# The q, k and v products of an attention stage: ordered by the step that reads them, and dealt out at an even load

### What is the reference?

```python
x_norm = _layernorm(x, ln1_w, ln1_b)
qkv = x_norm @ qkv_w.T + qkv_b
q, k, v = ...                       # [heads, tokens, 64]
kk = look_around(k)                 # windows e-1, e, e+1
vv = look_around(v)
sim = jnp.einsum('bnid,bnjd->bnij', q, kk)
attn = jax.nn.softmax(jnp.where(valid, sim, neg), axis=-1)
out = jnp.einsum('bnij,bnjd->bnid', attn, vv)
x = x + (attn_out @ proj_w.T + proj_b)
```

### What was edited?

Each unit gets a latest step (a little ahead of the one that reads it), an earliest step (from which its place in the ring buffers is free) and a cost. Units are sorted by the latest step. Those with a latest step below 0 are done ahead of the loop: the eight K units of group 0, Q of blocks 0 to 2 and the first V half of tiles 0 to 2, 14 units in place of 24, in the order K0, Q0, K1 to K7, Q1, V, V, V, Q2. The other ten of group 0 go into the loop. There a unit is emitted when its latest step is reached or while the load spent stays below an even share for 116 steps, counting the other work of TensorE. The norms of group 1 that are left over follow in steps 0 to 6; the others start at steps 10, 44 and 78 instead of 0, 16 and 48.

```diff
     def group_units(g):
+        t0, t1 = 4 * g, min(4 * g + 4, NT_EXT)
+        q0 = max(1, t0)
+        us = []
+        for m in range(8):
+            us.append((max(0, 8 * (t0 - 2) + m) - 3, 8 * (t0 - 10) + 1,
+                       (t1 - t0) / 4, lambda m=m: qk_unit(g, "K", m)))
+            us.append((8 * (q0 - 1) + m - 3, 8 * (t0 - 6) + 1,
+                       (min(17, t1) - q0) / 4, lambda m=m: qk_unit(g, "Q", m)))
+        for e in range(t0, t1):
+            for n in range(2):
+                us.append((max(0, 8 * (e - 2)) + 4 * n - 2, 8 * (e - 7) + 2, 1.0,
+                           lambda e=e, n=n: v_unit(e, n)))
+        return sorted(us, key=lambda u: u[0])
...
-    us = group_units(0)
-    us = us[0:8] + us[16:24] + us[8:16]
-    for i, u in enumerate(us):
-        ev = u()
-        ev()
-        for f in todo[:1]:
-            f()
-        todo = todo[1:]
-    for f in todo:
-        f()
+    units = [(*u, g) for g in range(5) for u in group_units(g)]
+    while units[0][0] < 0:
+        units.pop(0)[3]()()
+        todo.pop(0)()
...
-    wins = {0: (1, 2, 14), 16: (2, 3, 30), 48: (3, 4, 30), 80: (4, None, 30)}
+    lnwin = {10: (2, 28), 44: (3, 28), 78: (4, 24)}
+    lnq, lnleft = todo, 7
+    FULL, CORE = 1.75, 1.35
+    extra = {2: 0.6, 3: 2.1, 4: 3.1, 6: 0.6}
+    spent = 0.0
+    share = (sum(u[2] for u in units) * FULL + 16 * sum(extra.values())) / 116
...
-        nu = -(-len(queue) // max(1, left))
-        for _ in range(min(nu, 2)):
-            if queue:
-                ...
-                evs.append(queue.pop(0)())
+        spent += extra.get(p % 8, 0.0)
+        while units and (units[0][0] <= p or (
+                spent + units[0][2] * FULL <= share * (p + 1) + 0.9
+                and units[0][1] <= p and units[0][4] in ready)):
+            ...
+            dl, rel, cost, u, g = units.pop(0)
+            evs.append(u())
+            spent += cost * FULL
+            T_qkvdone = (ES["tensor"], ES["tensor"].n)
```

More of the change, by code:

```diff
@@ L982, in build_program @@
         tail[123 + 2 * q] = lambda q=q: fold_unit(q)
+    ready = {0}
     s_pair(0)
     softmax_pair(0)
-    queue = []
-    lnq = []
-    wins = {0: (1, 2, 14), 16: (2, 3, 30), 48: (3, 4, 30), 80: (4, None, 30)}
-    left = 1
-    first_q = 0
-    for p in range(0, NP + 6):
[L991 to L1000, removed]
+    lnwin = {10: (2, 28), 44: (3, 28), 78: (4, 24)}
[4 more added lines that the diff above has]
+    share = (sum(u[2] for u in units) * FULL + 16 * sum(extra.values())) / 116
+    T_qkvdone = None
+    for p in range(0, NP + 6):
+        if p in lnwin:
+            g, lnleft = lnwin[p]
+            assert not lnq and all(u[4] > g - 2 for u in units)
+            lnq = [f for e in range(4 * g, min(4 * g + 4, NT_EXT))
+                   for f in ln_parts(e) + [lambda e=e: ln_unit(e)()]]
         if p + 1 < NP:
@@ L1028, in build_program @@
         if 113 <= p < 119:
-            assert not queue and not lnq
+            assert not lnq
             q = p - 113
@@ L1048, in build_program @@
             fill((p - 104) // 2)
-        nu = -(-len(queue) // max(1, left))
-        for _ in range(min(nu, 2)):
-            if queue:
[L1052 to L1055, removed]
-                evs.append(queue.pop(0)())
-                T_qkvdone = (ES["tensor"], ES["tensor"].n)
+        spent += extra.get(p % 8, 0.0)
+        while units and (units[0][0] <= p or (
+                spent + units[0][2] * FULL <= share * (p + 1) + 0.9
+                and units[0][1] <= p and units[0][4] in ready)):
+            if len(evs) == 2:
+                for ev in evs:
+                    ev()
+                evs = []
+            dl, rel, cost, u, g = units.pop(0)
+            assert rel <= p and dl >= p and g in ready, (p, dl, rel, g)
+            evs.append(u())
+            spent += cost * FULL
+            T_qkvdone = (ES["tensor"], ES["tensor"].n)
         for ev in evs:
@@ L1062, in build_program @@
             lnq.pop(0)()
-        left -= 1
+            ready |= {g for g in range(5)
+                      if all(e in T_tr for e in range(4 * g, min(4 * g + 4, NT_EXT)))}
         lnleft -= 1
```

### What did one profiled run look like?

One profiled execution on the slowest core, in us unless ns is written; L12 is line 12 of the kernel. 1 busy time (PEld: TensorE's weight loads), 2 busy tenths in 40 slices (PEclk: granted clock), 3 DMA queues, 4 the chain that ended last, 5 costly groups with the idle time before them and its releaser, 6 DMA issues.

```text
span 1398.7 us, 24162 instructions; the slowest of 8 cores (1380.3 to 1398.7 us)
## 1 busy us (share of the span) xinstructions
PE 1164.6 (83%) x8733; PEld 688.2 (49%) x8733; DVE 668.6 (48%) x1275; ACT 483.5 (35%) x1098; POOL 286.5 (20%) x347
## 2 busy tenths in 40 slices
PE   2268988897997887769999998989999984889992
PEld 0134444454454544436666666655666642444551
DVE  1565576777656566652245353525354342322231
ACT  0124454555555554312222322222322331323330
POOL 3211110010100000101022221212212332545431
PEclk9569999998999996779999999999999997999997
DMA  9999723437457567989655474736441996878764
GB/s 163 179 199 152 162 77 91 106 106 119 79 93 121 90 124 158 267 193 219 160 167 115 114 135 93 167 60 166 62 140 38 303 304 179 139 136 153 134 121 82
DMA packets 88043, 198.16 MB, mean 142 GB/s; under 512 B 9760, under 2 KB 42816, under 8 KB 83824
## 3 DMA queue, kind: packets, MB, share of 16 engines
q0 software_dynamic: 57120, 86.20, 41.8%
q1 hardware_dynamic: 29344, 108.00, 23.6%
q10 hardware_dynamic: 1456, 2.36, 0.6%
HBM read 190.60 MB, written 94.23 MB: 204 GB/s over the span
## 4 chain that ended last, share of the span: by engine, by line
PE 54%; DMA 19%; DVE 11%; issue 6%; ACT 5%; POOL 2%; SPq 1%; another core or an unknown queue 0%; DVEq 0%; ACTq 0%; POOLq 0%
PE bank L242 18%; PE pair L242 13%; PE bank L1124 9%; DMA y<-arena 8%; DMA arena<-s_x 5%; PE bank L1395 5%; PE bank L250 3%; DMA arena<-s_w 3%; DMA arena<-wmod 3%; ACT arena L598 2%; DVE arena L594 2%; PE pair L570 1%; PE pair L1350 1%; PE bank L620 1%; SPq L235 1%
## 5 line engine op out<-in xcount | busy, mean ns | idle before, releaser
L242 PE MATMUL pair<-arena 128*128 128x256 bf16 (+1 forms) x2560 | 346.6, 282 | 8.4 <-SPq L205 4.3
L242 PE MATMUL bank<-arena 128*128 128x512 bf16 (+5 forms) x1392 | 286.2, 354 | 32.8 <-ACT arena L518 8.5
L242 PEld LDWEIGHTS pair<-arena 128*128 128x128 bf16 x2560 | 246.7, 99 | 99.3 <-issue 20.9
L1124 PE MATMUL bank<-arena 128*128 128x512 bf16 x1024 | 267.0, 381 | 5.0 <-DVE arena L1143 3.1
L1114 ACT ACTIVATE arena<-pair,fc1b_fm 128x256 bf16<-128x256 f32 x256 | 121.3, 474 | 341.4 <-PE pair L242 339.5
L598 ACT ACTIVATE arena<-pair,arena 128x384 bf16<-128x384 f32 x256 | 146.5, 578 | 176.2 <-DVE arena L594 149.6
L242 PEld LDWEIGHTS bank<-arena 128*128 128x128 bf16 (+1 forms) x1392 | 116.5, 102 | 170.1 <-issue 80.5
L250 PE MATMUL bank<-ident_bf,arena 128*128 128x128 bf16 x1056 | 95.5, 238 | 73.6 <-DVE arena L472 18.2
L1124 PEld LDWEIGHTS bank<-arena 128*128 128x128 bf16 x1024 | 100.5, 98 | 76.9 <-issue 12.3
L250 PEld LDWEIGHTS bank<-ident_bf,arena 128*128 128x128 bf16 x1056 | 75.0, 106 | 109.2 <-issue 94.7
L594 DVE TENSOR_REDUCE arena<-pair 128x2 f32<-128x768 f32 x128 | 121.9, 953 | 7.2 <-PE pair L582 3.3
(11 more groups left out here) (146 smaller groups left out, 1145.2 us busy)
## 6 DMA issues: line engine op xcount, KB each, us to landing
arena<-s_w SPq DMA_DIRECT2D x32, 1024.0 KB, 24.8
arena<-x_ext SPq DMA_DIRECT2D x34, 512.0 KB, 7.7
s_w<-w_in POOLq DMA_DIRECT2D x16, 1024.0 KB, 12.7
arena<-wmod POOLq DMA_DIRECT2D x16, 512.0 KB, 10.9
s_w<-wfc1T POOLq DMA_DIRECT2D x8, 1024.0 KB, 17.0
s_w<-wfc2T POOLq DMA_DIRECT2D x8, 1024.0 KB, 23.2
s_h<-arena SPq DMA_DIRECT2D x16, 512.0 KB, 5.9
arena<-s_h SPq DMA_DIRECT2D x16, 512.0 KB, 9.2
```

Of the source, the lines that this page charges most:

```text
L242: fn = (lambda e, l=l, r=r, i=i: e.matmul(out, l, r, start=(i == 0), stop=(i == n - 1)))
L1124: T_2[mu] = run("tensor", lambda e, lt=lt, n=n, b=b: e.matmul(bf(b)[:, :], tT[mu % 4][:, ts(lt, 128)], wf2[:, m, ts(n, 512)], start=(m == ...
```

### What were the times without the change?

| | us |
|---|---|
| time, median of 3 | 1410.17 |
| the profiled execution's own time | 1400.23 |
| its span on the slowest core | 1398.7 |
| TensorE busy (PE) | 1164.6 (83%) |
| VectorE busy (DVE) | 668.6 (48%) |
| ScalarE busy (ACT) | 483.5 (35%) |
| GpSimd busy (POOL) | 286.5 (20%) |
| units of group 0, ahead of the loop | about 88 to 131 |
| the attention loop | 132 to about 624 |

### What was predicted before the run?

TensorE bounds the part ahead of the loop; each loop step takes the longer of TensorE's work and the softmax chain. Start 10 us earlier, loop 15 us shorter, 2 us lost: predicted 1387 us, 8 times in 10 between 1363 and 1409.

### What happened to the run time?

Change in run time: -0.44%.

| | before | after | ratio |
|---|---|---|---|
| median of 20 runs each | 1412.39 us | 1406.47 us | 0.9956 (0.9938 to 0.9974) |
| both again, on a second chip | 1402.57 us (27 runs) | 1390.58 us (10 runs) | 0.9916 (0.9887 to 0.9945) |

What follows compares the result with a forecast made beforehand.

Steps and rivals of the forecast that it cites:

- the loop 15 us shorter: Loop up to about step 113: 423 us by interpolation against 418 us, less 20 us, leaves it 15 us shorter.
- The start: Ahead of the loop: ten units taken out, worth 15 us, less 5 us for Q0's wait, start the loop 10 us earlier.
- 5 us off for Q0: Ahead of the loop: Q0, now second, waits for VectorE to scale the weights, estimated at 5 us.
- The 20 us for the loaded steps: In the loop: keeping units off the loaded steps takes 0.15 to 0.2 us more off each, 20 us.
- prices for a first and a second unit: In a loop step: a unit costs 1.1 us when one is added, 2.6 us when a second is.
- The first term: Loop, 113 steps: about 91 units at 1.1 us on top of 2.86 make 423 us; the old order took 418 us.
- nearly no double and no empty steps: Loop ahead of step 113: the old order has 12 double and some 29 empty steps, the new nearly none of either.
- room for half a unit or more at no cost: Empty loop step, 2.86 us: bound by the softmax chain, while TensorE could do half a unit or more in it.
- the 15 us forecast: In the loop: the ten moved units, worth 8.75 full ones, bring it the same 15 us of matmuls.
- 2 us had been put there: Last 15 steps, behind the load VectorE's norm waits for: weights come free later, 2 us lost.

### Why was the prediction wrong?

The direction was right and the size was not: 23 us were forecast, 6 us measured (12 us on the second chip). A unit, below, is eight accumulating matmuls of q, k or v, counted by width; a second unit is one that stands in a step beside another; the mean core is the mean span of the 8 cores.

**The main cause.** What the change gains is the earlier start of the loop, and little else. On the second chip the loop starts at 117.2 us in place of 134.2 us. It then takes 413.7 us up to step 112 in place of 409.7 us, so 4.0 of the 17.0 us go back, and 12.7 us are left where the FFN starts, beside 12 us in the time. The forecast wanted the loop 15 us shorter; that part never came.

**The start: 10 us forecast, 16 to 17 us measured.** The forecast took 5 us off for Q0, which follows the folding of Q and needs its scaled weights. It waited 0.60 us. The 5 us were too much, and the miss was in the change's favour.

**The 20 us for the loaded steps: the step that failed.** The forecast's loop is a sum of two terms. By prices for a first and a second unit the new order should take 423 us where the old one took 418 us, 5 us more, since it has the moved units to do as well. Then 20 us were taken off, 0.15 to 0.2 us a step, because units no longer stand in the steps that are loaded already, those with a projection above all. The first term came out: the loop got 2.5 us (first chip) and 4.0 us (second) longer. The 20 us are what is missing. The test of them is the kernel with all of group 0 done ahead of the loop as before and only the even load in it: 3 full units are left in the steps with a projection, where the old order has 20.5, and steps 0 to 112 took 412.3 us against 409.7 us, 2.6 us more and not 20 less. With the new head in both, going from the old crowded order (22 units in those steps) to the even load (9 units) saved 421.3 - 413.7 = 7.6 us, and this has the gain from fewer crowded steps at the start in it. The even load's loss lies at least in part in steps with three units, of 10.1 and 9.8 us, which the rule makes when it pays out the share that has grown while no unit could be given. With the share taken over 104 steps in place of 116 this got out of hand: ten units in one step, 22.16 us, and a kernel slower by 2.1%.

**That the first term came out is luck.** The forecast read 2.86 us for a step with no unit, 4.0 us with one and 6.6 us with two from three stretches of 20 us, and so 1.1 us for a first unit and 2.6 us for a second. Those stretches differed in more than units: the one with single units also had a part of a layer norm in each step, and that with double units was the start of the loop with two parts a step and its waits. Eight steps that differ in one thing at a time give 0.65 us for a first unit (27.64 against 22.43 us), 0.44 us for a part of a norm (31.19 against 27.64 us), and 1.46 or 1.91 us for a second unit (42.90 against 31.19 us, 43.97 against 28.72 us). Put to the old order (72 first units, 10 second ones), the forecast's own prices give 428 us, 10 us above what it took, so with the same prices on both sides the even order would have come out 5 us ahead. It was also assumed that the new order has nearly no double and no empty steps. It has 15.5 units beyond the first of their step (the old one 10, not 12) and 34 empty steps of 113 (the old one 31). Making it more even would not have helped as it was tried: with 4.75 such units and 25 empty steps the loop took 414.4 us, against 413.7 us.

**What double steps can give.** Doing two of the four groups two units a step, 20 more second units, made the loop 23.4 us longer, 1.2 us for each. Ten second units turned into first ones would save 8 to 13 us by these prices, an estimate.

**Why an even load saves little.** It was argued that an empty step has room for half a unit or more at no cost. That is nearly so: eight half units in eight steps cost 1.2 us (23.65 against 22.43 us). But the new order has 90.75 units for 113 steps, and most of its stretches of eight steps hold seven, where TensorE is busy 96% of the time, as it is with eight. Three stretches with one unit a step and one with none (6 units per 8 steps) come to (3 x 27.64 + 22.43) / 4 = 26.3 us; the new kernel's stretch with six units and four parts of norms takes 25.20 us, or 23.4 us less the norms at 0.44 us. That is 3 us per eight steps at its best. With seven units it is 1 us (26.53 us with two parts, 25.7 us less these, against 27.0 us). Over the loop, on the second chip:

```
              before: units, norm parts, us    after: units, norm parts, us
steps 0-15            24       24     84.8        13.75      16      73.0
steps 16-95           54       36    272.5        66         54     281.9
steps 96-111           4        0     52.4        11          0      58.9
```

At the prices above, steps 16 to 95 would take 272.5 + 12 x 0.65 + 18 x 0.44 = 288.2 us; they take 281.9 us, so by this estimate the even load saves 6 us there. Steps 96 to 111 would take 57.0 us and take 58.9 us.

**What was not counted.** Ten parts of group 1's norms moved into the loop with the units. At 0.44 us they cost 4 us, an estimate. With the 8.75 moved units at 0.65 us, 5.7 us, the loop had 10 us more to do, not the 15 us forecast. Neither half of the change reaches the whole: the new head alone (14 units in place of 24 ahead of the loop, the old crowded order in it) gave 1.0013 (0.998 to 1.0046), the even load alone 1.0054 (1.0031 to 1.0076), both together 0.9916 (0.9887 to 0.9945) on one chip. With the new head alone the loop started 17 us earlier and took 11.6 us more. 9.2 us of these fall into steps 0 to 15, which took 94.0 us with the moved units crowded into them, against 84.8 us before.

**The last steps and behind them.** The load of tiles that VectorE's norm waits for took 25.41 us in place of 23.56 us, and the steps from 112 to the start of the FFN took 79.3 in place of 75.7 us on the first chip; 2 us had been put there. On the second chip they took 77.3 and 77.1 us, so this is not surely the change's. Behind the start of the FFN the code is the same. In the profiled executions the mean core took from there to its end 770.2 us before and 778.9 us after on the first chip, and 769.3 and 771.9 us on the second. The first chip's loss lies in part in the FFN, where TensorE waited for the norm of the next tiles 14.4 us a core before and 18.1 us after; on the second chip 16.1 and 15.8 us.

**What stays open.** The time is that of the slowest core. Over the runs behind the ratios on the second chip the mean core took 1387.9 us before, 1379.5 us in the new kernel and 1381.5 us with at most one unit a step, and the slowest core stood 12.1, 9.5 and 16.8 us above it. So the new kernel's gain is 8.4 us on the mean core and 2.6 us in the spread of the cores, and the kernel with at most one unit a step, 10 us slower in its timed runs, loses 2 us on the mean core and 7 us in the spread. What sets the spread no run here tells. With the new head alone (the same 14 units ahead of the loop, but two units a step at its start) the FFN starts 6.2 us earlier in the trace, and the mean core gains 1.2 us over its runs; with the even load alone the loop is 2.6 us longer and the mean core loses 9.5 us. Both gaps are open. So is why late units seem dear: steps 96 to 111 took 59 us with 11 units against 52 us with 4, 0.9 us a unit, but also 52.6 us with none, which makes it 0.6 us a unit from there. A deal without the three-unit steps but otherwise like the new kernel's was not tried.

### What carries over to other kernels?

Price a piece of filler work from stretches that hold the same steps and differ in that piece alone; a stretch of fixed length mixes in norms, start-up and clock, and here it made the first unit nearly twice as dear (1.1 us for 0.65) and the second dearer too (2.6 us for 1.5 to 1.9). When a forecast subtracts a modelled time from a measured one, put the model to the kernel before as well: here it was 10 us off there. Count from the program how even the new order really is before its evenness is given a price. Spreading work evenly pays only where there is slack left: TensorE was at 75% with nothing added and at 96% with seven or eight units in eight steps, and there the order hardly mattered. One profiled execution tells where time goes in it, not what the kernel takes: with the new head alone it showed 7 us on the mean core where 10 runs show 1 us. A rule that hands out work by a running share should not let the share grow while it has nothing to hand out, or it pays the arrears in one step, while the softmax stands still.

### What did the runs show of the hardware?

- In eight steps without a unit the granted clock was 0.80, and 0.70 where norms slowed the steps to 26.21 us; with one unit a step it was 1.00 at 96% busy. So part of the empty steps ran at the lower of the two levels, 1.2 GHz, and units filled time that TensorE would have spent slow. The Trainium skill says on its page "TensorE: Matmul & The Clock Gate", in Part 1 on the clock gate, that the throttled state is the default and that activity releases it; these rows agree, with 1.00 in the full stretches and 0.70 and 0.80 in the empty ones.
- Cores with the same program take different times for the same FFN: from its first to its last matmul 496 us on core 1 and 518 us on core 2 of the old kernel on the second chip. The waits of these two between 640 and 1110 us (who waited for whom: us in total, times, longest), core 1 and then core 2:

```profile
PE pair L250 <- DVE arena L943: 9.7, 8, 2.1
```

```profile
PE pair L250 <- DVE arena L943: 24.1, 5, 5.9
```

In the timeline of core 2 the norm behind one such wait was itself held by a load:

```profile
719.40 0.69 DVE L258 BATCH_NORM_STATS2 stz<-arena 128x6 f32<-128x512 f32 x1 [8.18 <-DMA arena<-s_x]
```

From 690 to 810 us and from 870 to 930 us the clock of core 2 was 0.94, and 1.00 on core 1. From 500 to 720 us the median load of this kind took 25.5 us in the new kernel, against 7.8 us over its whole span, and the median cast of expert weights 40.1 us, against 12.7 us (on the first chip; the old kernel has 23.6 and 37.1 us there). The Trainium skill, "Trainium Kernel Development and Optimization", Key Constraints, says that the queues of the three issuing engines share the same 16 DMA engines and interleave. The DMA share of 1.02 from 540 to 580 us in the new kernel says that all 16 were busy there; no run here takes one queue's work away to show what it costs the others.
